# Cross attention with a routed MLP on one core: when the shared MLP's split weights are loaded

## What was changed

Set 0 is waited for where it was, at attention's beginning, but its six loads are no longer issued there. Each of the loop's steps u = 6 to 11 issues one of them, after its own loads of q and k (steps up to 9 have them) and its two chunks. The loads of all other sets are as before.

```diff
+            def load_part(s, n):
+                cols = slice(CHUNK_AT[n], (CHUNK_AT + [SET])[n + 1])
+                sp.dma_start(ring[:, place_of(s), cols].bitcast(F32), split_tab[s, :, cols]).then_inc(ring_ld, 16)
+
+            def set_stored(s):
                 for h in range(2):
                     sp.wait_ge(hl_st[h], at(hl_st[h], 16 * (NCH // 2) * (s + 1)))
                 sp.wait_ge(tail_st, 32 * (s + 1))
                 if s:
                     sp.wait_ge(ring_ld, LOADED * s)
+
+            def load_set(s):
+                set_stored(s)
                 for n in range(NCH):
-                    cols = slice(CHUNK_AT[n], (CHUNK_AT + [SET])[n + 1])
-                    sp.dma_start(ring[:, place_of(s), cols].bitcast(F32), split_tab[s, :, cols]).then_inc(ring_ld, 16)
+                    load_part(s, n)
...
-            load_set(0)
+            set_stored(0)
             for u in range(1, UNITS + 1):
                 for n in range(2):
                     if u - 1 + QBUF < UNITS:
                         if n == 0:
                             sp.wait_ge(st_ps, 8 * u)
                         load_unit(u - 1 + QBUF, (n, n + 1))
                     finish(FRONT_CHUNKS + 2 * u - 2 + n)
+                if UNITS - NCH <= u < UNITS:
+                    load_part(0, u - (UNITS - NCH))
```

More of the change, by code:

```diff
@@ L412, in finish @@
                     load_raw(c + 2)
-            def load_set(s):
+            def load_part(s, n):
+                cols = slice(CHUNK_AT[n], (CHUNK_AT + [SET])[n + 1])
+                sp.dma_start(ring[:, place_of(s), cols].bitcast(F32), split_tab[s, :, cols]).then_inc(ring_ld, 16)
+            def set_stored(s):
                 for h in range(2):
```

## What the kernel has to compute

```python
x = x + _L0_xattn_ref(_layernorm(x), ctx_1024, ctx_1024, ...)   # x: 4 x 512 x 256, f32
x = x + _L0_ffn_ref(_layernorm(x), ...)

# attention: q = query @ Wq + bq, k = key @ Wk + bk, v = value @ Wv + bv, 16 heads of 16;
# heads 0-7 in segments of 256 tokens, heads 8-15 in segments of 512 at dilation 2 (offset 1)
scores = einsum('bnqhd,bnkhd->bnhqk', qi, ki) * scale
x = einsum('bnhqk,bnkhd->bnqhd', softmax(scores), vi)
return (sigmoid(query @ Wg + bg) * attn_out) @ Wo + bo

# MLP: one shared and 8 experts, top 2 by the router; H 256, I 704
gu = x @ wgu
y = (silu(gu[:, :704]) * gu[:, 704:]) @ wd
out = base_y + sum over e of cw[:, e] * ye
```

## The kernel as it stood

| | |
|---|---|
| median of 3 runs | 690.7 us (690.14 to 691.29) |
| profiled execution | 689.79 us, span 688.0 us |
| TensorE matmul busy | 603.0 us, 88% |
| VectorE busy | 367.2 us, 53% |
| ScalarE busy | 260.1 us, 38% |
| GpSimd busy | 254.2 us, 37% |
| DMA | 138.07 MB, mean 201 GB/s |
| mean granted TensorE clock | 0.968 |

### Profiler output for the unedited kernel

One profiled execution on the slowest core, in us unless ns is written; L12 is line 12 of the kernel. 1 busy time (PEld: TensorE's weight loads), 2 busy tenths in 40 slices (PEclk: granted clock), 3 DMA queues, 4 the chain that ended last, 5 costly groups with the idle time before them and its releaser, 6 DMA issues.

```text
span 688.0 us, 14526 instructions
## 1 busy us (share of the span) xinstructions
PE 603.0 (88%) x4445; PEld 535.5 (78%) x4446; DVE 367.2 (53%) x824; ACT 260.1 (38%) x517; POOL 254.2 (37%) x202
## 2 busy tenths in 40 slices
PE   1999684999998545988999999999999999999993
PEld 1888454666666333888999999999999999999992
DVE  7674673677765546488998443333333333333331
ACT  1554333454545112553333333333333333333331
POOL 5465222545434434333323303334243333424321
PEclk9999897999999978999999999999999999999998
DMA  7798989999995898465654435864545583712212
GB/s 222 269 294 268 235 303 285 279 302 263 281 301 185 278 351 269 175 227 187 212 201 146 146 118 190 283 206 127 194 130 171 157 285 73 263 34 32 44 16 23
DMA packets 73833, 138.07 MB, mean 201 GB/s; under 512 B 8672, under 2 KB 44256, under 8 KB 73792
## 3 DMA queue, kind: packets, MB, share of 16 engines
q1 hardware_dynamic: 63520, 125.72, 56.2%
q0 software_dynamic: 7488, 10.23, 8.7%
q10 hardware_dynamic: 2784, 1.59, 1.0%
HBM read 82.46 MB, written 55.05 MB: 200 GB/s over the span
## 4 chain that ended last, share of the span: by engine, by line
PE 68%; DVE 12%; DMA 6%; SPq 4%; issue 4%; ACT 2%; POOL 1%; ACTq 1%; POOLq 0%; DVEq 0%
PE bank L1021 10%; PE bank L1022 9%; PE bank L1023 9%; PE bank L1049 5%; PE bank L1052 5%; PE bank L1033 5%; PE bank L925 5%; PE bank L1051 4%; PE bank L858 3%; PE bank L892 3%; DMA k_st<-qk_tab 2%; DVE rinv L1311 2%; PE bank L916 2%; DMA xn_tab<-xn 2%; PE bank L917 2%
## 5 line engine op out<-in xcount | busy, mean ns | idle before, releaser
L548 POOL TENSOR_TENSOR hl<-raw,hl 128x768 fp32r<-128x768 f32 x54 | 99.0, 1833 | 193.1 <-ACT hl L697 193.1
L1525 DVE TENSOR_TENSOR act<-sg,bank 128x384 f32<-128x384 f32 x110 | 57.2, 520 | 173.3 <-PE bank L1023 153.1
L631 POOL DMA_INDIRECT out<-ye,toki x39 | 61.8, 1585 | 165.4 <-ACT ye L775 126.6
L754 ACT ACTIVATE sg<-bank 128x384 f32<-128x384 f32 x110 | 51.1, 465 | 171.5 <-PE bank L1023 171.5
L1021 PE MATMUL bank<-ring,xjh 128*128 x312 | 104.1, 334 | 3.5 <-issue 3.2
L1049 PE MATMUL bank<-ring,act_h 128*128 (+1 forms) x330 | 102.3, 310 | 5.2 <-DVE y_s L1550 3.9
L1023 PE MATMUL bank<-ring,xjh 128*128 x312 | 100.6, 322 | 0.0
L1022 PE MATMUL bank<-ring,xjl 128*128 x312 | 100.5, 322 | 0.0
L1052 PE MATMUL bank<-ring,act_l 128*128 (+1 forms) x330 | 90.5, 282 | 0.0
L761 ACT ACTIVATE act_h<-bank 128x384 fp32r<-128x384 f32 x110 | 54.1, 492 | 76.6 <-PE bank L1033 76.6
L1051 PE MATMUL bank<-ring,act_h 128*128 (+1 forms) x275 | 77.4, 281 | 0.0
(11 more groups left out here) (175 smaller groups left out, 1154.4 us busy)
## 6 DMA issues: line engine op xcount, KB each, us to landing
split_tab<-hl SPq DMA_DIRECT2D x36, 704.0 KB, 4.6
ring<-split_tab SPq DMA_DIRECT2D x36, 704.0 KB
raw<-L_ffn_exp_wgu SPq DMA_DIRECT2D x32, 352.0 KB, 5.2
split_tab<-hl SPq DMA_DIRECT2D x9, 768.0 KB, 4.4
ring<-split_tab SPq DMA_DIRECT2D x9, 768.0 KB
q_st<-qk_tab SPq DMA_DIRECT2D x48, 128.0 KB, 4.7
k_st<-qk_tab SPq DMA_DIRECT2D x96, 64.0 KB, 4.5
ring<-split_tab SPq DMA_DIRECT2D x9, 640.0 KB
```

Of the source, the lines that this page charges most:

```text
L548: pool.tensor_tensor(hl[r][:, 1, :], raw[r][:, :], hl[r][:, 0, :].bitcast(F32), ALU.subtract).then_inc(lo_rdy, 1)
L631: pool.indirect_dma_start(out[:, :], bass.IndirectOffsetOnAxis(toki[:, t:t + 1], 0), ye[t % DEEP][:, :], None, compute_op=ALU.add).then_in ...
```

## On the chip

The kernel now needs 0.76% less time.

| | before | after |
|---|---|---|
| median | 690.81 us | 685.53 us (684.5 to 686.43) |
| ratio | | 0.9924, 95% interval 0.9904 to 0.9944 |
| profiled execution, span | 689.79, 688.0 us | 684.73, 683.0 us |
| TensorE matmul busy | 603.0 us | 604.5 us |
| VectorE busy | 367.2 us | 374.2 us |

The kernel is 5.3 us faster; 10.1 us were forecast, and the time lies just outside the range.

A forecast was written before the change was run, and what follows sets the result against it. TensorE was taken to set the end through attention and the MLPs, held up once by a transfer where the change acts. 690.7 - 11.5 (wait and clock) + 1.5 (added loads) = 680.7 us, range 678.0 to 685.5.

The forecast's parts named there:

- The wait early in attention: TensorE before unit 3: the whole 9.63 us wait for k_st comes back, 11.5 us with the slow clock's cost.
- 1.9 us of slow clock: Stretch 110 to 120: about 5.6 us at half speed, 3.9 of them with TensorE at work, cost about 1.9 us more.
- The step that failed: 1.5 us for the parts: Loop steps 6 to 11: three loads ahead of units 9 to 11 make these land later; charged 1.5 us.
- a few us of slack: Loads of units 9 to 11: about 5 us of extra traffic set against this slack, leaving a 1.5 us charge.
- It should reach the end.: Between attention and the MLP nothing depends on absolute time, so the 11.5 us gain should reach the kernel's end.
- The last three parts: The last three of the six loads in steps 6 to 11 meet no unit loads and should be free.
- The strongest way to the other side: Attention already DMA-limited: 10.5 us return as waits in units 8 to 11, splitting falls 3 us more behind; 692.7 us.
- 10.5 us of DMA time: The six shared-MLP weight loads, 4 x 704 + 768 + 640 KB, need about 10.5 us of all DMA engines at 401 GB/s.

## Review

### Why the prediction named the right cause and twice the gain

The kernel went from 690.81 to 685.53 us. The main cause of the gain: the six weight loads of the shared MLP ("parts" from here on), 4.3 MB, no longer stand ahead of the loads of q and k of the unit that TensorE needs next, so that this unit takes 9.92 us less. The main cause of what is missing from the forecast 10.1 us: three of the parts now stand ahead of the loads of the last three units, which take 4.49 us more.

- **The wait early in attention.** Forecast: the 9.63 us for unit 3's k_st go, with 1.9 us of slow clock behind them, 11.5 us. Measured: the unit with the wait took 21.77 us and takes 11.85 us now. The wait is gone entirely: the unit's last k_st load goes out 7.5 us sooner, and its k_st loads land after 3.1 us in place of 10.2. The clock there is back from 0.77 and 0.72 to 1.00. The term was 1.6 us too large. A unit without a wait took 11.43 us before, so wait and clock together had cost 10.3 us and not 11.5; the changed kernel's unit is 0.4 us longer than such a unit for the reason given below. The oversized part is the clock: from the first matmul behind the wait to the unit's end it took 11.70 us, and 11.25 us in the next unit at full clock, so the slow clock cost some 0.45 us and not 1.9. The forecast halved all of TensorE's slow time; but part of it fell where a unit at full clock stands idle 0.54 us for VectorE's maxima.
- **The step that failed: 1.5 us for the parts.** The forecast set about 5 us of extra DMA traffic, three parts of 1.75 us, against "a few us of slack" and kept 1.5. It took 4.49 us: the last three units took 38.78 us where they had taken 34.29, with waits of 1.46, 3.34 and 1.23 us for k_st. With the parts all behind the last load of q and k these units took 34.28 us and the kernel 680.84 us, ratio to before 0.9854 (0.9823 to 0.9886) against 0.9924 (0.9904 to 0.9944) for the change. With all six parts ahead of these loads they took 47.18 us in an execution of 697.21 us, the longest of ten, and the kernel 691.89 us in the median. So the three parts ahead of these loads cost the 4.5 us, and not the lack of a pause; 3.0 us of it is what the forecast left out.
- **Why so much of the traffic came through.** The step weighed bytes against slack and left out the order in which SyncE issues. The DMA share was 1.09 and 1.05 from 160 to 180 and from 180 to 200, and the lateness went from one load to the next: a raw load took 10.28 us from issue to landing, ScalarE and GpSimd split it, and SyncE waited for the split before it issued the second half of a unit's loads. With all loads of a unit issued ahead of its chunks, and the same traffic, the last units took 35.00 us, 0.7 more than before the change, while ScalarE stood 22.5 us for raw loads in place of 14.0. The time of that kernel, 683.56 us, ratio 0.9906 (0.9881 to 0.9931), can't be told from that of the change, so only the path of the waits is shown, not its price.
- **Not foreseen: +1.24 us in the units between.** In three of these five units GpSimd's split of a chunk starts together with VectorE's small copy of the maxima, which then takes 1.82 us in place of 0.17, and the subtraction behind the copy 1.19 to 1.20 in place of 0.17; the unit takes 11.84 us in place of 11.44. Before, none of the five had it. A wait that keeps them apart brought every unit from the second on to 11.42 to 11.45 us. In time its gain didn't show (681.15 against 680.84 us).
- **"It should reach the end."** From the MLP's first matmul to the end it took 411.3 us in both. Between attention and the MLP 0.77 us were lost in the profiled execution. TensorE's longest wait for xn (VectorE's normalised input) grew there from 6.96 to 9.02 us, but that is not where they went: TensorE stood idle 26.45 us in all in this stretch, 0.65 less than before, and worked 36.18 us in place of 34.76, at a mean granted clock of 0.81 against 0.83. Why the clock was lower there stays open.
- **The last three parts.** Forecast as free, and no cost shows: with even all six behind the last unit's loads, the units from turn 8 on took 11.4 us and the stretch up to the MLP 61.83 us, against 61.86 before.

The terms add up to the miss, with the profiled gain of 5.0 us: 1.6 us for the early wait, 3.0 for the parts, 1.24 and 0.77 not foreseen make 6.6 us less than forecast, and the 1.58 us by which the profiled execution was ahead when unit 3 was to be scored give some of it back; nothing ties these to the change.

The strongest way to the other side, 692.7 us by full repayment of the traffic, is near what the kernel with all six parts ahead of the last unit loads takes (691.89 us). Its 10.5 us of DMA time should be 10.8: the parts are 4224 KB of 1024 bytes, 4.33 MB at 401 GB/s; the 680.7 us don't rest on it. The forecast named the mechanism and gave it too little.

### What to carry to other kernels

Where the DMA share of a stretch stands at full, don't charge extra traffic against a slack that no row shows: three parts of 1.75 us ahead of needed loads cost 4.49 us here, and only 0.7 us once the needed loads were issued first. Move a bulk load behind the last load that somebody waits for, not merely away from the first. In program order, a load that stands behind a store waits for everything that the store waits for: SyncE stood 3.05 and 1.91 us so ahead of two such stores.

### What the runs showed of the hardware

- A copy of 128 x 16 on VectorE took 1.82 us in place of 0.17 where a GpSimd subtraction of 128 x 768 with its inputs in SBUF had started 0.03 us earlier; it ended with it (108.77 + 1.82 = 110.59 against 108.74 + 1.83 = 110.57). The VectorE subtraction of 128 x 16 behind it took 1.19 us in place of 0.17 and ended with GpSimd's next instruction (111.82 against 110.52 + 1.27 = 111.79). Where the copy started ahead of the split, it took 0.17 us. The Trainium skill, SBUF — State Buffer, "Who interferes with whom", says that a VectorE copy in a two-port mode and a GpSimd instruction share a port pair, and that the second to start blocks until the first is done. The trace agrees with the blocking: 1.83 us of GpSimd, 1.82 us of copy. That the copy ran in such a mode no run here shows.
- The Trainium skill, DMA: Bandwidth & Descriptors, "Issuing engines are not separate DMA queues", says that DMAs started by ScalarE, SyncE or GpSimd run on the same 16 engines and interleave. SyncE starts all the loads compared here, so the runs show the sharing only among its own: with 0, 3 and 6 parts of 0.7 MB ahead, the 64 KB loads of k_st took 4.7, 7.6 and 9.9 us to land (medians of one execution each, the last its kernel's longest of ten).
- The program up to attention is the same in all eight kernels, yet TensorE's first transpose of the maxima, early in attention, came at 74.88 to 77.33 us in their profiled executions: differences of 1 to 2 us between two spans have to be placed by stage before they are explained.
